# A one-layer transformer with routed experts on one core: the second table of tiles goes to VectorE, and four key sums of the last pair with it

## The diff under test

Four things change. VectorE takes the key tiles 2 and 3 of each half in the last pair (`more`), with a semaphore of its own (`more_sums`), and `wait_sum` sends each waiter to the right semaphore. The second table (`sort`, `experts`, `rows`) goes from GpSimd to VectorE, where it stands behind the places of the last sequence, one part after each of three tiles; its end is told by `last_table`. The scatters of the last sequence stand at 8.85 instead of 8.9 in GpSimd's list, ahead of the result of tile 6. The first table stays on GpSimd, with its part `experts` at 49.0 instead of 41.1, behind most scatters of the third sequence. On ScalarE the normalised tiles of the third sequence come in groups of three instead of four, and each turned tile is copied a third of a step earlier in the list.

```diff
-               rk=8.45, place=(7.5, 8.66), scatter=8.9))
+               rk=8.45, place=(7.5, 8.66), scatter=8.85))
...
-            if kt > 1 and ((u, half) != LAST_HALF or kt < TPB - DIRECT):
+            if 1 < kt < TPB // 2 and u == NPAIR - 1:
+                dve.append((g + 0.35, ("more", u, half, kt)))
+            elif kt > 1 and ((u, half) != LAST_HALF or kt < TPB - DIRECT):
                 pool.append((g + 1.5, ("sum", u, half, kt)))
...
-                act.append((after + when["xn"] + (t // 2 if b < SPLIT - 1 else t // 4) * 2 + 0.01 * t, ("rxn", b, t)))
+                act.append((after + when["xn"] + (t // 2 if b < SPLIT - 1 else t // 3) * 2 + 0.01 * t, ("rxn", b, t)))
...
-    for n, (x, y, table) in enumerate(((STAGE * LAST + 39.7, 0.5, (41.1, 50.0)), (STAGE * BATCH + 8.4, 0.2, (8.75, 8.8)))):
+    for n, (x, y) in enumerate(((STAGE * LAST + 39.7, 0.5), (STAGE * BATCH + 8.4, 0.2))):
         pe.append((x, ("cn", n)))
         dve.append((x + y, ("cn", n)))
-        pool.append((STAGE * (LAST + n) + table[0] - 0.1, ("sort", n)))
-        for i in range(2):
-            pool.append((STAGE * (LAST + n) + table[i], ("table", n, i)))
+    for x, y, part in ((41.0, 8.8, "sort"), (49.0, 9.8, "experts"), (50.0, 10.8, "rows")):
+        pool.append((STAGE * LAST + x, (part, 0)))
+        dve.append((STAGE * BATCH + y, (part, 1)))
...
-        act.append((x - 2 + 0.3 if t > 1 else TAIL - 1.95 + 0.01 * t, ("turn", t)))
+        act.append((x - 2.05 if t > 1 else TAIL - 1.95 + 0.01 * t, ("turn", t)))
...
+        def wait_sum(eng, u, half, kt):
+            if kt < 2:
+                eng.wait_ge(first_sums, 2 * u + half + 1)
+            elif ("sum", u, half, kt) in KEY_SUMS:
+                eng.wait_ge(key_sums, KEY_SUMS["sum", u, half, kt])
+            else:
+                eng.wait_ge(more_sums, MORE_SUMS["more", u, half, kt])
...
-                        if u in (0, EARLY):
-                            sp.wait_ge(tables_done, n + 1)
+                        if u == 0:
+                            sp.wait_ge(tables_done, 1)
+                        elif u == EARLY:
+                            sp.wait_ge(last_table, 1)
...
+                    elif kind == "more":
+                        kt = e[3]
+                        g = STEPS * u + TPB * part + kt
+                        dve.wait_ge(exp_done, g + 1)
+                        wait_sum(dve, u, part, kt - 1)
+                        nc.vector.tensor_tensor(ps[part][:], ps[part][:], pr[:, g % RING, :], ALU.add).then_inc(more_sums, 1)
...
+                    elif kind == "sort":
+                        dve.wait_ge(zeroed, 6)
+                        dve.wait_ge(tables_done, 1)
+                        dve.wait_ge(cn_done, 2)
+                        tiles_of_experts(nc.vector, link, c, 1)
+                    elif kind == "experts":
+                        table_of_experts(nc.vector, link, c, 1)
+                    elif kind == "rows":
+                        table_of_rows(nc.vector, link, c, 1, last_table)
```

More of the change, by code:

```diff
@@ L221 @@
 SCANNED = counted(DVE_ORDER, ("fwd", "both"))
+KEY_SUMS = counted([e for e in POOL_ORDER if e[0] == "sum"], ("sum",))
+MORE_SUMS = counted(DVE_ORDER, ("more",))
 def home(e):
@@ L410, in place_rows, with tiles_of_experts @@
     nc.vector.scalar_tensor_tensor(c.slot[:, b * TPB:(b + 1) * TPB], c.first[b % 2][:], float(REGION), c.t1[:], ALU.mult, ALU.add).then_inc(slot_done, 1)
-def tiles_of_experts(nc, link, c, n):
+def tiles_of_experts(eng, link, c, n):
     own, before = c.raw[:, EXPERTS:], c.raw[:, EXPERTS - 1:2 * EXPERTS - 1]
-    link(nc.gpsimd.tensor_scalar(c.nt[:], c.cnt[:], 1.0 / P, (n * (P - 1)) / P - 0.5 + 0.5 / P, ALU.mult, ALU.add))
-    link(nc.gpsimd.tensor_scalar(c.nt[:], c.nt[:], 1.5 * 2.0 ** 23, None, ALU.add))
-    link(nc.gpsimd.tensor_scalar(own, c.nt[:], -1.5 * 2.0 ** 23, None, ALU.add))
+    link(eng.tensor_scalar(c.nt[:], c.cnt[:], 1.0 / P, (n * (P - 1)) / P - 0.5 + 0.5 / P, ALU.mult, ALU.add))
+    link(eng.tensor_scalar(c.nt[:], c.nt[:], 1.5 * 2.0 ** 23, None, ALU.add))
+    link(eng.tensor_scalar(own, c.nt[:], -1.5 * 2.0 ** 23, None, ALU.add))
@@ L421, in tiles_of_experts @@
     if n == 0:
-        link(nc.gpsimd.tensor_copy(c.be[0][:, EXPERTS:], own))
-        link(nc.gpsimd.tensor_copy(c.shift[:], before))
-    else:
-        link(nc.gpsimd.tensor_tensor(c.be[0][:, EXPERTS:], own, c.done[:], ALU.subtract))
-        link(nc.gpsimd.tensor_tensor(c.shift[:], before, c.done[:], ALU.subtract))
+        link(eng.tensor_copy(c.be[0][:, EXPERTS:], own))
+        link(eng.tensor_copy(c.shift[:], before))
+    else:
+        link(eng.tensor_tensor(c.be[0][:, EXPERTS:], own, c.done[:], ALU.subtract))
+        link(eng.tensor_tensor(c.shift[:], before, c.done[:], ALU.subtract))
@@ L427, in tiles_of_experts @@
     for k in range(3):
         a, d = c.be[k], c.be[k + 1]
[L429 to L438, removed]
@@ L441, in folded, with tiles_taken @@
-def folded(nc, link, c, src, tiles):
+        link(eng.tensor_tensor(d[:, EXPERTS:], a[:, EXPERTS:], a[:, EXPERTS - 2 ** k:2 * EXPERTS - 2 ** k], ALU.add))
+    link(eng.tensor_tensor(c.base[:], c.be[3][:, EXPERTS:], c.be[0][:, EXPERTS:], ALU.subtract))
+def tiles_taken(eng, link, c):
+    link(eng.tensor_scalar(c.done[:], c.be[3][:, EXPERTS:], float(EARLY), None, ALU.min))
+    link(eng.tensor_scalar(c.nt[:], c.base[:], float(EARLY), None, ALU.min))
+    link(eng.tensor_tensor(c.done[:], c.done[:], c.nt[:], ALU.subtract))
@@ L444, in folded @@
+def folded(eng, link, c, src, tiles):
     fold = c.fold[:, 0:tiles, :]
[L445 to L450, removed]
+    link(eng.tensor_tensor(fold, src[:, :, 0:4], src[:, :, 4:8], ALU.add))
+    link(eng.tensor_tensor(fold[:, :, 0:2], fold[:, :, 0:2], fold[:, :, 2:4], ALU.add))
+    link(eng.tensor_tensor(c.row[:, 0:tiles], fold[:, :, 0], fold[:, :, 1], ALU.add))
@@ L453, in table_of_experts @@
+def table_of_experts(eng, link, c, n):
     tiles = PART_TILES[n]
@@ L455, in table_of_experts, with table_of_rows @@
     cmp, low = c.cmp[:, 0:tiles, :], c.low[:, 0:tiles]
[L456 to L465, removed]
+    link(eng.tensor_tensor(cmp, over_e(c.small[:, SM_TILE:SM_TILE + tiles], tiles), over_t(c.base[:], tiles), ALU.subtract))
+    link(eng.tensor_scalar(cmp, cmp, 0.0, None, ALU.is_ge))
+    folded(eng, link, c, cmp, tiles)
+    link(eng.tensor_scalar(c.row[:, 0:tiles], c.row[:, 0:tiles], -1.0, None, ALU.add))
+    link(eng.tensor_copy(c.te[:, at], c.row[:, 0:tiles]))
+    link(eng.tensor_scalar(low, c.row[:, 0:tiles], float(-REGION), None, ALU.mult))
+    link(eng.tensor_tensor(low, low, c.small[:, SM_ROW:SM_ROW + tiles], ALU.add))
+def table_of_rows(eng, link, c, n, tables_done):
     tiles = PART_TILES[n]
@@ L470, in table_of_rows @@
     cmp, low = c.cmp[:, 0:tiles, :], c.low[:, 0:tiles]
[L471 to L477, removed]
+    link(eng.tensor_tensor(cmp, cmp, over_t(c.shift[:], tiles), ALU.mult))
+    folded(eng, link, c, cmp, tiles)
+    link(eng.tensor_scalar(c.row[:, 0:tiles], c.row[:, 0:tiles], float(-P), None, ALU.mult))
+    link(eng.tensor_tensor(low, low, c.row[:, 0:tiles], ALU.add))
+    link(eng.tensor_scalar(c.row[:, 0:tiles], c.small[:, SM_TILE:SM_TILE + tiles], c.be[3][:, 2 * EXPERTS - 1:2 * EXPERTS], None, ALU.is_lt))
+    link(eng.tensor_tensor(low, c.row[:, 0:tiles], low, ALU.mult))
+    eng.tensor_copy(c.first_row[:, at], low).then_inc(tables_done, 1)
 def rank(nc, c, b, dst, r):
@@ L593, in phase_attention @@
         max_full, red_done, neg_set = sem("max_full"), sem("red_done"), sem("neg_set")
-        first_sums, key_sums = sem("first_sums"), sem("key_sums")
+        first_sums, key_sums, more_sums = sem("first_sums"), sem("key_sums"), sem("more_sums")
         o_copied, rcp_done, norm_done = sem("o_copied"), sem("rcp_done"), sem("norm_done")
@@ L611, in phase_attention @@
         h_full, hid_ready, y_full, y_sum, y_ready = sem("h_full"), sem("hid_ready"), sem("y_full"), sem("y_sum"), sem("y_ready")
-        last_rcp, last_norm = sem("last_rcp"), sem("last_norm")
+        last_rcp, last_norm, last_table = sem("last_rcp"), sem("last_norm"), sem("last_table")
         chain, steps = Count(sem("embed_chain")), Count(sem("scale_steps"))
         WEIGHTS, LATER = 7, 4
+        def wait_sum(eng, u, half, kt):
[5 more added lines that the diff above has]
+                eng.wait_ge(more_sums, MORE_SUMS["more", u, half, kt])
         def cols(half):
             return slice(half * HALF, (half + 1) * HALF)
-        def part_of(t):
-            return int(t >= EARLY)
         def small_bank():
@@ L686, in _ @@
                     if kind == "load":
-                        n, r = part_of(u), u % X_RING
-                        if u in (0, EARLY):
-                            sp.wait_ge(tables_done, n + 1)
+                        r = u % X_RING
+                        if u == 0:
+                            sp.wait_ge(tables_done, 1)
+                        elif u == EARLY:
```

(28 more changed lines are left out.)

## The program it belongs to

```python
def reference(x, conv_w, W_qkv, W_out, b_out, Ws, bs, W1, b1, W2, b2):
    h = tok(x, conv_w)                         # out[b,t] = sum_k conv_w[:, x[b,t+k-1], k]
    h = h + attn(layernorm(h), W_qkv, W_out, b_out)
    h = h + ffn(layernorm(h), Ws, bs, W1, b1, W2, b2)
    return h

def attn(x):                                   # 4 x 1024 x 128, 8 heads of 64
    q, k, v, t = split(x @ W_qkv)
    out1 = softmax(q @ k.T * 64 ** -0.5) @ v
    attn2 = exp(-abs(i - j) / e); attn2 = attn2 / attn2.sum(-1)
    return concat(out1, attn2 @ t) @ W_out + b_out

def ffn(xt):                                   # 4096 tokens, 8 experts, hidden size 512
    probs = softmax(xt @ Ws + bs)
    e = argmax(probs)
    y = gelu(xt @ W1[e] + b1[e]) @ W2[e] + b2[e]
    return y * max(probs)
```

## The kernel as it stood

| | |
|---|---|
| time, median of 3 runs | 926.36 us (926.24 to 928.63) |
| the profiled execution | 927.03 us, span 925.2 us |
| TensorE busy | 835.9 us (90%) |
| VectorE busy | 591.0 us (64%) |
| ScalarE busy | 450.8 us (49%) |
| GpSimd busy | 694.9 us (75%) |
| chain that ended last, by engine | TensorE 66%, VectorE 11%, GpSimd 10%, issue 7%, DMA 3% |

### One profiled run, no edit

One profiled execution on the slowest core, in us unless ns is written; L12 is line 12 of the kernel. 1 busy time (PEld: TensorE's weight loads), 2 busy tenths in 40 slices (PEclk: granted clock), 3 DMA queues, 4 the chain that ended last, 5 costly groups with the idle time before them and its releaser, 6 DMA issues.

```text
span 925.2 us, 16676 instructions
## 1 busy us (share of the span) xinstructions
PE 835.9 (90%) x6107; PEld 488.1 (53%) x6107; DVE 591.0 (64%) x808; ACT 450.8 (49%) x714; POOL 694.9 (75%) x498
## 2 busy tenths in 40 slices
PE   0489999999999999999999999999999987976894
PEld 0145554545564545455645454555545543765793
DVE  0566668765566786876567768776657764454462
ACT  0335465544445665444456654444465433364462
POOL 4628889878877998778968777688666889337873
PEclk9979999999999999999999999999999999979798
DMA  5200111100001211011001010121110022012420
GB/s 173 74 1 1 31 30 36 35 8 13 24 2 34 64 42 48 17 34 58 4 13 50 3 49 7 33 59 38 25 39 13 14 58 58 22 43 96 120 82 16
DMA packets 57122, 36.25 MB, mean 39 GB/s; under 512 B 40652, under 2 KB 48200, under 8 KB 57041
## 3 DMA queue, kind: packets, MB, share of 16 engines
q1 hardware_dynamic: 52208, 22.56, 10.2%
q0 software_dynamic: 4832, 12.63, 4.2%
HBM read 26.74 MB, written 8.10 MB: 38 GB/s over the span
## 4 chain that ended last, share of the span: by engine, by line
PE 66%; DVE 11%; POOL 10%; issue 7%; DMA 3%; ACT 1%; SPq 1%; DVEq 0%; POOLq 0%; ACTq 0%
PE values L1208 18%; PE max_scores L1195 8%; PE misc L1215 5%; PE scores L1172 5%; PE scores L1176 5%; PE scores L1178 5%; PE scores L1174 5%; DVE mx L967 4%; POOL psum_keys L847 3%; PE misc L1328 3%; PE misc L1224 3%; PE misc L1238 3%; DVE psum_keys L984 2%; POOL out L814 2%; PE scores L1305 2%
## 5 line engine op out<-in xcount | busy, mean ns | idle before, releaser
L847 POOL TENSOR_TENSOR psum_keys<-psum_keys,probs 128x1024 f32<-128x1024 f32 x190 | 458.3, 2412 | 121.5 <-ACT probs L873 104.8
L967 DVE TENSOR_REDUCE mx<-max_scores 128x2 f32<-128x1024 f32 x252 | 307.8, 1221 | 191.3 <-PE max_scores L1195 190.8
L873 ACT ACTIVATE probs<-scores 128x1024 f32<-128x1024 f32 x256 | 249.9, 1025 | 227.2 <-PE scores L1178 219.4
L1208 PE MATMUL values<-probs,v 128*64 128x512 f32 x1024 | 244.2, 597 | 2.0 <-ACT o_out L938 2.0
L1208 PEld LDWEIGHTS values<-probs,v 128*64 128x64 f32 x1024 | 70.4, 137 | 115.8 <-issue 108.0
L1195 PE MATMUL max_scores<-k_hi,q_hi 64*128 64x512 f32 x504 | 117.4, 462 | 15.6 <-DVE mx L967 14.8
L1195 PEld LDWEIGHTS max_scores<-k_hi,q_hi 64*128 64x128 f32 x504 | 49.5, 193 | 123.1 <-issue 81.1
L1172 PE MATMUL scores<-q_hi,k_hi 64*128 64x512 f32 x512 | 102.4, 396 | 0.9 <-ACT probs L873 0.9
L1176 PE MATMUL scores<-q_hi,k_lo 64*128 64x512 f32 x512 | 101.4, 392 | 0.0
L1174 PE MATMUL scores<-q_lo,k_hi 64*128 64x512 f32 x512 | 101.4, 392 | 0.0
L1178 PE MATMUL scores<-max_rows,ones_rows 64*128 64x512 f32 x512 | 101.2, 391 | 0.0
(11 more groups left out here) (165 smaller groups left out, 914.4 us busy)
## 6 DMA issues: line engine op xcount, KB each, us to landing
den<-den_inverse_rows SPq DMA_DIRECT2D x62, 128.0 KB, 2.9
x_and_w_qk<-sorted_rows SPq DMA_DIRECT2D x39, 129.0 KB, 2.1
weights_of_experts<-experts SPq DMA_DIRECT2D x8, 578.0 KB, 4.4
max_rows<-neg_max SPq DMA_DIRECT2D x128, 1.0 KB, 2.0
sorted_rows<-pad_row_s SPq DMA_DIRECT2D x9, 129.0 KB, 2.1
den_by_query<-den SPq DMA_DIRECT2D x62, 2.0 KB, 2.0
den_inverse_rows<-den_by_query SPq DMA_DIRECT2D x62, 2.0 KB, 1.8
out<-row_out,row_id POOLq DMA_INDIRECT x39, 2.5
```

The source lines that it names most:

```text
L847: nc.gpsimd.tensor_tensor(ps[half][:], ps[half][:], pr[:, g % RING, :], ALU.add).then_inc(key_sums, 1)
L873: nc.scalar.activation(pr[:, g % RING, :], s_ps[g % 2][:], ACT.Exp, scale=SCALE).then_inc(exp_done, 1)
L967: nc.vector.tensor_reduce(mx2[:, t, :, kt], max_tile(STEPS * u + 2 * t + kt), AX.X, ALU.max).then_inc(red_done, 1)
L1208: last = nc.tensor.matmul(o_ps[r, :], vb[p][:, kt, r], pr[:, g % RING, cols(a)], start=(kt == 0), stop=(kt == TPB - 1))
```

## Expected

The prediction took GpSimd to hold two stretches near the end, the last pair's key sums and the expert stage: 926.4 - 5.5 - 7.5 = 913.4 us, between 907 and 920.

## Timing with the edit

Change in run time: -0.93%.

| | before | after |
|---|---|---|
| time, median of 4 runs | 926.68 us (926.24 to 928.63) | 918.06 us (916.88 to 920.61) |
| ratio | | 0.9907, 95% interval 0.9881 to 0.9932 |
| span of the profiled execution | 925.2 us | 916.3 us |
| GpSimd busy | 694.9 us | 678.0 us |
| VectorE busy | 591.0 us | 600.0 us |

The change is 8.6 us faster. Where that comes from is read off four marks that each trace has: GpSimd's first step of the first table (`ntile`, in pair 15), VectorE's first product of the expert stage (tile 0), its product of tile 15, and the end of the span. Table 1 holds the stretches between them, for all kernels of this study.

The account below looks back on a forecast made before the run.

Parts of the forecast that it names:

- a forecast of 7.5: Expert stage: with scatters at once and the second table on VectorE, some 7.5 of 13.8 us VectorE idle time remain as gain.
- the late row ids: Expert stage: GpSimd reads next row ids at 857.4, tile 16's load waits, VectorE idles 13.8 us; ids come about 12 us earlier.
- 13.8 us of idle time: Expert stage: VectorE stands idle for 13.8 us before 864.0, ahead of the second product of tile 14.
- 28 linked steps of 0.25 us: Expert stage: VectorE makes the second table in 7 us, which push tiles 7 to 13 back by about 5.5.
- moving a part of the first table was put at zero: First table's move, like ScalarE's reordering, was put at zero, since it moves work without removing it.
- the four adds of key sums: Last pair: 10 us off GpSimd, at most 7.7 us idle time back to TensorE, counted as 5.5 us gain.
- The row maxima that VectorE reduces for TensorE: Way to slower: added sums delay last maxima some 5 us, table steps cost 14 us, ending near 931 us; chance slower 0.03.

## Looking back

### Why the prediction was right, and where it was not

The forecast was 913.4 us, between 907 and 920; measured were 918.06 us, near the upper end. Direction and range held, but the gain was 8.6 us instead of 13.0, and the missing part lies in one step.

**The main cause of the gain: the second table, which tells the expert and the first row of the late tiles, left GpSimd, so that the scatters of the last sequence and the table were made side by side.** Before, GpSimd made the table from 832.1 us and began the eight scatters at 845.0; after, it scatters from 833.0 to 843.2 while VectorE ends the table at 844.2. The stretch from VectorE's product of tile 0 to that of tile 15 in the expert stage fell from 62.4 to 54.6 us, 7.8 us, against a forecast of 7.5. With this part alone the kernel took 917.08 us instead of 926.6 (ratio 0.9897, 0.9861 to 0.9932), with 6.9 us in that stretch.

**The reason given for that gain was only half of it.** The forecast named the late row ids: the load of tile 16 waits for them, and TensorE turns tile 16 ahead of the product of tile 14. That wait is real, but with the row ids alone copied earlier the kernel took 927.71 us (ratio 1.0018, 1.0002 to 1.0034): tile 14 came at once and tile 15 waited 12.0 us, because the load of tile 17 needs all scatters. Getting the scatters out early on GpSimd, with the table behind them, did not help either (928.0 us, ratio 1.0012, 0.9989 to 1.0034): the table then ended at 862.4 and held the weights of the late tiles. On GpSimd, table, scatters and row ids stand one behind the other, and in each order that was tried the late tiles wait for the sum of them; it took another engine for the table to change that. That the forecast of this stretch came out so close is partly luck: the change brings row ids and scatters forward together, so the half that was not seen cost nothing, and 13.8 us of idle time less 5.5 for the table would have been 8.3, not the 7.5 put in the sum; with the 6.4 us by which the table in fact pushed the tiles back it is 7.4.

**The price on VectorE was sized well.** The forecast took 28 linked steps of 0.25 us, 7 us. The trace has 27, and they stand in three blocks (834.0 to 835.8, 837.8 to 840.0, 841.8 to 844.2), 6.4 us together; on GpSimd the same steps took 12.3 us (832.1 to 844.4). Counted from tile 0, tile 13 came 6.4 us later than before (50.6 against 44.2), where 5.5 were forecast.

**The step that failed: moving a part of the first table was put at zero, as work that is moved and not removed.** In the last pair of heads 5.5 us were forecast for the four adds of key sums that VectorE takes over, and the stretch from GpSimd's first step of the first table to tile 0, which holds that pair, fell by 1.0 us (77.9 to 76.9). With the four adds alone, and the first table where it was, the same stretch fell by 5.0 us (to 72.9) and the kernel took 922.32 us (ratio 0.9958, 0.9923 to 0.9992). With all of the change but that part of the table in its old place, the stretch fell by 4.9 us (to 73.0) and the kernel took 913.57 us (ratio 0.9866, 0.9828 to 0.9904), near what had been forecast for the whole change. So the adds were sized well, and the move cost 3.9 us of their gain. Of these, 2.3 us lie ahead of TensorE's sum over the first half of the pair, which GpSimd's adds hold back, and 1.6 behind it. Three things are seen in the trace of the change:

- At the old place GpSimd cannot use the time that is freed: it is idle for 1.46 us, ahead of the sums of the pair before. The profile names no releaser, but ScalarE makes the exponentials of these sums only from 729.9 to 731.8, and GpSimd's add starts at 731.0.
- At the new place the part stands ahead of the last pair's adds, whose first exponential is ready at 760.7 while the adds begin at 767.7, and beside VectorE's added sums. Its 4.4 us became 6.2: the first step took 1.40 us instead of 0.42 and a fold 1.10 instead of 0.24, each at the time of one of VectorE's two added sums (752.9 to 756.5 and 757.6 to 758.9) and ending within 0.3 us behind it. At the same place without VectorE's added sums the part took 4.4 us again, and these steps 0.41 and 0.24. The Trainium skill, in "SBUF — State Buffer" (section "SBUF: two separate sides"), says that a VectorE operation with two inputs in SBUF and a GpSimd operation that reads SBUF share a port pair, which the one that starts first holds for its whole instruction while the other blocks. The long steps agree with that; no run here takes the port by itself.
- TensorE therefore waits 3.47 us for the sum of the first half, up to 778.9, and its granted clock is 0.77 from 780 to 785 us: 0.50, its level of 1.2 GHz, in the first two of these and 1.00, 2.4 GHz, in the last two. With the part back in its place it does not wait, stays at 1.00, and needs 22.4 us instead of 24.1 from that sum to tile 0.

The row maxima that VectorE reduces for TensorE, named as the way to a slower kernel, were held back a little (TensorE waits 2.05 us for one at 757.7; the longest such wait there was 1.64 us before), but at TensorE's sum over the first half the adds on GpSimd came last, not the maxima.

Open: ScalarE's new order was not tried by itself. The three kernels that have it together with the table on VectorE need 53.5 to 54.6 us from tile 0 to tile 15, the one without it 55.4. Open is also why the changed kernel without the four adds took 918.74 us, only 0.7 more than with them: from the first table to tile 0 its trace needs 4.0 us more (81.0 against 76.9), but it reaches the first table 4.6 us earlier, in code that both share.

### What to carry to other kernels

Moving work on the engine that sets the pace of a stage is not free: ask what the engine does in the gap that it leaves (it may just wait there), and who waits behind the new place. Where an idle stretch has one releaser in the profile, ask what would be the next one and how much later it comes; here clearing the one that the profile named, or changing the order on the same engine, gave nothing. Work of one engine that is given to a neighbour is priced by steps of that neighbour in the trace, and where the two engines slow each other also by rows in which both are busy.

### What the runs showed of the hardware

VectorE's added sum of two 128x1024 tiles, in the first half of the last pair, took 1.21 us where GpSimd was at a scatter and 3.64 to 4.47 us beside GpSimd's adds and products, and GpSimd's scatters (`DMA_INDIRECT`), mostly about 0.97 us each beside VectorE's other work, took 1.78 to 1.96 us beside its adds. Two scatters that became longer in this way, by 1.8 us together, account for the adds on GpSimd beginning 1.6 us later after the first table where the table had not been moved (39.48 against 37.84 us). The Trainium skill, in "SBUF — State Buffer" (section "SBUF: two separate sides"), also says that GpSimd cannot write the descriptors of a DMA that it issues while VectorE runs an operation in a two-port mode. The Trainium skill, in "SBUF — State Buffer" (section "Who interferes with whom"), says that `tensor_tensor` has no such mode and that a probe with it did not seem to stall a DMA. The adds here are `tensor_tensor` operations, and the scatters beside them took about twice as long; no run shows what in the scatter waits.
